# Two heads' score matmuls on separate row halves of the array, with the maxima matmuls regrouped

### What does this kernel compute?

```python
# first layer, on layernorm(x); the second differs in how q is made and in gates on its output
q = (x @ Wq.T + bq).reshape(b, s, 16, 8)
k = (x @ Wk.T + bk).reshape(b, s, 16, 8)
v = (x @ Wv.T + bv).reshape(b, s, 16, 8)
w = jnp.einsum('bshd,bzhd->bhsz', q, k) / jnp.sqrt(8.)
w = jax.nn.softmax(w, axis=-1)
vw = jnp.einsum('bhsz,bzhd->bshd', w, v).reshape(b, s, 128)
x = x + vw @ Wo.T + bo
```

### Which lines change?

The zeros go. The query and key tiles hold each head on its own half of the rows, and a scores matmul reads 50 rows (48 and the two of the maximum) starting at row 0 or row 64. The maxima matmuls read 24 rows of the same tiles, so the maxima's own tiles `MXQ` and `MXK`, their loads and the zero fills are gone; the tiles have three buffers in place of two. The four maxima matmuls of a step go by halves of keys first and heads second (head 0, head 1, head 0, head 1), where before they went head by head. The values matmuls read `VA` itself, not a copy loaded for each pair. All pairs are written out, with no loop on the chip.

```diff
-        STQ = sb("STQ", [128, 2, 2, S], BF16)
-        STK = sb("STK", [128, 2, S], BF16)
-        MXQ = sb("MXQ", [128, 2, 2, S], BF16)
-        MXK = sb("MXK", [128, 2, S], BF16)
-        VR = sb("VR", [128, 2, VPAIR])
+        STQ = sb("STQ", [128, BUFS, S], BF16)
+        STK = sb("STK", [128, BUFS, S], BF16)
...
-            def maxima(pm, u, qt, it):
-
-                if qt == 0 and isinstance(pm, int) and pm == 0:
-                    pe.wait_ge(ld_queries, 4 * 16)
-                    pe.wait_ge(ld_first, 8 * 16)
-                elif qt == 0:
-                    pe.wait_ge(ld_mx[u], 64 * (it + u))
-                for hh in range(2):
-                    wait(pe, mx_taken, 2 * TILES * pm + 2 * qt + hh - 1)
-                    for kh in range(2):
-                        here = slice(kh * HALF, (kh + 1) * HALF)
-                        last = nc.tensor.matmul(MX[:, hh, here], MXQ[:, u, hh, qt * 128:(qt + 1) * 128],
-                                                MXK[:, u, here], start=True, stop=True)
-                    last.then_inc(mx_ready, 1)
+            def maxima(pm, qt):
+
+                u = pm % BUFS
+                if qt == 0:
+                    if pm == 0:
+                        pe.wait_ge(ld_queries, 4 * 16)
+                        pe.wait_ge(ld_first, 8 * 16)
+                    elif pm == 1:
+                        pe.wait_ge(ld_second, 4 * 16)
+                    else:
+                        pe.wait_ge(ld_st[u], 64 * (pm // BUFS + 1))
+                for kh in range(2):
+                    here = slice(kh * HALF, (kh + 1) * HALF)
+                    for hh in range(2):
+                        rows = slice(HEAD_ROWS * hh, HEAD_ROWS * hh + MROWS)
+                        if kh == 0:
+                            wait(pe, mx_taken, 2 * TILES * pm + 2 * qt + hh - 1)
+                        done = nc.tensor.matmul(MX[:, hh, here], STQ[rows, u, qt * 128:(qt + 1) * 128],
+                                                STK[rows, u, here], start=True, stop=True)
+                        if kh == 1:
+                            done.then_inc(mx_ready, 1)
...
-                    nc.tensor.matmul(score_bank(p, s, j), STK[:, u, s * 128:(s + 1) * 128],
-                                     STQ[:, u, hh, half * HALF:(half + 1) * HALF],
-                                     start=True, stop=True).then_inc(st_ready, 1)
+                rows = slice(HEAD_ROWS * hh, HEAD_ROWS * hh + CROWS + 2)
...
+                nc.tensor.matmul(score_bank(p, s, j), STK[rows, u, s * 128:(s + 1) * 128],
+                                 STQ[rows, u, half * HALF:(half + 1) * HALF],
+                                 start=True, stop=True).then_inc(st_ready, 1)
...
-                    last = nc.tensor.matmul(PV[32 * g:32 * g + VROW, :], VR[:, u, v:v + VROW],
+                    last = nc.tensor.matmul(PV[32 * g:32 * g + VROW, :], VA[:, p, v:v + VROW],
...
+                    scores(p, s, 0)
+                    scores(p, s, 1)
+                    for ahead, qt in due(p, s):
+                        if p + ahead < ALL_PAIRS:
+                            maxima(p + ahead, qt)
+                    scores(p, s, 2)
+                    scores(p, s, 3)
...
-            nc.vector.memset(STQ[:].bitcast(F32), 0.0).then_inc(fill_ready, 1)
```

More of the change, by code:

```diff
@@ L30 @@
 MROWS = 3 * DH
+HEAD_ROWS = 64
+BUFS = 3
+SCORE_HEADS = (0, 1, 0, 1)
 MAIN_PARTS = {"q": (0, 0, 1), "k": (1, 0, 0)}
@@ L91, in at_step @@
 def at_step(work, p, s):
-    return work.get((p, s), []) if isinstance(p, int) else []
+    return work.get((p, s), [])
 def extra_at(p, s):
-    return [EXTRA[p, s]] if isinstance(p, int) and (p, s) in EXTRA else []
+    return [EXTRA[p, s]] if (p, s) in EXTRA else []
 def extras_before(p, s=0):
@@ L105, in last_tile @@
 def last_tile(p, s, turning=False):
-    if not isinstance(p, int):
-        return None
     turned = (p if s >= TURN_STEP and not turning else p - 1, TURN_STEP)
@@ L113, in due @@
 def due(p, s):
-    if not isinstance(p, int) or p not in FIRST_STEPS:
+    if p not in FIRST_STEPS:
         return [(1 + (s + AHEAD) // TILES, (s + AHEAD) % TILES)]
@@ L234, in moe_attention_program @@
         small_ready = sem("small_ready")
-        ld_mx = [sem(f"ld_mx{u}") for u in range(2)]
-        ld_st = [sem(f"ld_st{u}") for u in range(2)]
+        ld_second = sem("ld_second")
+        ld_st = [sem(f"ld_st{u}") for u in range(BUFS)]
         ld_m = [sem(f"ld_m{u}") for u in range(2)]
@@ L265, in moe_attention_program @@
         g_dve, g_act, out_ready, out_stored = sem("g_dve"), sem("g_act"), sem("out_ready"), sem("out_stored")
[L267 to L276, removed]
         def xb_use(p, s):
@@ L285, in wait @@
         def wait(eng, s, value):
-            if not isinstance(value, int) or value > 0:
+            if value > 0:
                 eng.wait_ge(s, value)
@@ L295, in wide @@
         def wide(p, s):
-            return isinstance(p, int) and (p, s) >= (ALL_PAIRS - 2, TURN_STEP)
+            return (p, s) >= (ALL_PAIRS - 2, TURN_STEP)
         def score_bank(p, s, j):
@@ L306, in load_first @@
                     if MAIN_PARTS[kind][c] == part:
-                        rows = slice(64 * hh + DH * c, 64 * hh + DH * (c + 1))
+                        rows = slice(HEAD_ROWS * hh + DH * c, HEAD_ROWS * hh + DH * (c + 1))
                         head = slice(DH * hh, DH * (hh + 1))
-                        to, source = ((MXQ[rows, 0, hh, :], QB[head, part, :]) if kind == "q" else
-                                      (MXK[rows, 0, :], KB[head, 2 - part, :]))
+                        to, source = ((STQ[rows, 0, :], QB[head, part, :]) if kind == "q" else
+                                      (STK[rows, 0, :], KB[head, 2 - part, :]))
                         eng.dma_start(to, source).then_inc(ld_queries if (kind, part) == ("q", 0) else ld_first, 16)
@@ L336, in _, with load, load_shift, store_result @@
                     sp.dma_start(R[:, :], wrow.to_broadcast([128, R_WIDTH])).then_inc(w_loaded, 16)
-            def load_max(p, u):
+            def load(p, done, lo=0, hi=COMBOS):
+                u = p % BUFS
                 for hh in range(2):
[L341 to L345, removed]
-                for hh in range(2):
[L348 to L354, removed]
+                    rows = slice(HEAD_ROWS * hh + DH * lo, HEAD_ROWS * hh + DH * hi)
+                    heads = slice(DH * (2 * p + hh), DH * (2 * p + hh + 1))
+                    sp.dma_start(STQ[rows, u, :], qc[lo:hi, heads, :]).then_inc(done, 16)
+                    sp.dma_start(STK[rows, u, :], kc[lo:hi, heads, :]).then_inc(done, 16)
+            def load_shift(p):
                 for hh in range(2):
                     for part in range(2):
[L358 to L362, removed]
+                        r = HEAD_ROWS * hh + CROWS + part
+                        sp.dma_start(STQ[r:r + 1, p % BUFS, :], NB[TILES * hh:TILES * (hh + 1), p % 2, part, :])\
+                          .then_inc(ld_m[p % 2], 16)
+            def store_result(p):
                 for hh in range(2):
@@ L365, in store_result, with pair @@
                         g = 2 * hh + qh
[L366 to L374, removed]
-                    sp.wait_ge(evac, p)
[L376 to L380, removed]
+                        sp.dma_start(os_[2 * p + hh:2 * p + hh + 1, qh], E[32 * g:32 * g + VROW, p % 2, :])\
+                          .then_inc(e_store[p % 2], 16)
+            def pair(p):
+                if p + 2 < ALL_PAIRS:
+                    if p > 0:
+                        sp.wait_ge(st_ready, 4 * TILES * p)
+                    if (p + 2) % PAIRS == 0:
+                        g = (p + 2) // PAIRS
+                        sp.wait_ge(main_stored, MAIN * g)
+                        sp.wait_ge(rest_stored, REST * g)
+                    load(p + 2, ld_st[(p + 2) % BUFS])
+                if p > 0:
+                    sp.wait_ge(evac, p)
+                    store_result(p - 1)
+                if p + 1 < ALL_PAIRS:
                     sp.wait_ge(nm_ready, p + 2)
-                    load_shift(1 - u)
-            sp.wait_ge(fill_ready, 2)
+                    load_shift(p + 1)
+            sp.wait_ge(fill_ready, 1)
             for kind, part, there in (("k", 0, k_first), ("q", 1, q_second), ("k", 1, k_second)):
@@ L391, in _ @@
             sp.wait_ge(first_main, MAIN)
-            load_max(1, 1)
-            sp.wait_ge(fill_ready, 4)
+            load(1, ld_second, 0, 3)
             sp.wait_ge(q_third, 1)
@@ L398, in _ @@
             sp.wait_ge(first_rest, REST)
-            sp.wait_ge(v_ready, 2)
-            load_scores(0, 0)
+            load(0, ld_st[0], 3, COMBOS)
+            load(1, ld_st[1], 3, COMBOS)
             sp.wait_ge(nm_ready, 1)
             load_shift(0)
[L403 to L416, removed]
+            for p in range(ALL_PAIRS - 3):
+                pair(p)
             sp.wait_ge(wl_zero, 1)
@@ L423, in _ @@
```

(149 more changed lines are left out.)

### Where does the old version spend its time?

How to read it: one execution, slowest core, us unless ns; L and a number is a source line. 1 busy time by engine, 2 the same in 40 slices (tenths; PEclk the granted TensorE clock), 3 DMA queues, 4 the chain that set the end, 5 groups by cost and what they waited for, 6 DMA issues and landing times.

```text
span 846.2 us, 13658 instructions
## 1 busy us (share of the span) xinstructions
PE 799.0 (94%) x4400; PEld 250.3 (30%) x4400; DVE 684.6 (81%) x803; ACT 602.6 (71%) x1128; POOL 140.8 (17%) x115
## 2 busy tenths in 40 slices
PE   4679999999999999999999999999999999999994
PEld 2222222222222333322222333332222222222222
DVE  5898888888888977888888887888888888888657
ACT  4357677777777676677777777677777777777791
POOL 3390000000001138260000134660000200000000
PEclk9699999999999999999999999999999999999997
DMA  3423111111002110041112210133111201110020
GB/s 92 167 94 120 36 36 36 31 31 34 23 27 81 43 36 27 19 177 36 36 36 64 61 30 10 36 103 116 31 33 34 78 27 35 36 36 26 27 73 25
DMA packets 30101, 44.48 MB, mean 53 GB/s; under 512 B 6088, under 2 KB 14312, under 8 KB 30052
## 3 DMA queue, kind: packets, MB, share of 16 engines
q1 hardware_dynamic: 26132, 30.79, 12.4%
q0 software_dynamic: 3920, 13.04, 4.5%
HBM read 24.89 MB, written 16.11 MB: 48 GB/s over the span
## 4 chain that ended last, share of the span: by engine, by line
PE 82%; DVE 9%; ACT 5%; issue 2%; DMA 1%; POOL 0%; SPq 0%; ACTq 0%; DVEq 0%
PE PV L517 28%; PE ST L504 26%; PE MX L460 22%; DVE NM L787 4%; ACT PT L652 3%; ACT E L667 2%; PE XB L560 1%; DVE RDEN L1005 1%; PE XB L491 1%; PE ST L557 1%; DVE stats L867 1%; PE XB L565 1%; PE XB L578 1%; PE XB L585 1%; DVE Z L1026 0%
## 5 line engine op out<-in xcount | busy, mean ns | idle before, releaser
L787 DVE TENSOR_REDUCE NM<-MX 128x1 f32<-128x1024 f32 x512 | 601.8, 1218 | 124.4 <-PE MX L460 121.2
L652 ACT ACTIVATE PT<-ST 128x512 f32<-128x512 f32 x1002 | 545.2, 597 | 198.1 <-PE ST L504 196.1
L504 PE MATMUL ST<-STQ,STK 128*128 128x512 bf16 x1002 | 315.5, 384 | 1.3 <-ACT PT L652 0.9
L460 PE MATMUL MX<-MXK,MXQ 128*128 128x512 bf16 x1024 | 269.1, 384 | 14.4 <-DVE NM L787 7.9
L517 PE MATMUL PV<-PT,VR 128*9 128x512 f32 x2048 | 267.7, 594 | 6.5 <-ACT E L667 6.5
L504 PEld LDWEIGHTS ST<-STQ,STK 128*128 128x128 bf16 x1002 | 82.2, 97 | 295.5 <-ACT PT L652 243.7
L460 PEld LDWEIGHTS MX<-MXK,MXQ 128*128 128x128 bf16 x1024 | 99.0, 98 | 142.5 <-DVE NM L787 21.4
L1115 POOL DMA_DIRECT2D ON<-head_sums x6 | 3.3, 549 | 364.7 <-DMA head_sums<-E 195.0
L517 PEld LDWEIGHTS PV<-PT,VR 128*9 128x9 f32 x2048 | 31.3, 88 | 68.0 <-issue 66.4
L1084 POOL TENSOR_TENSOR RN<-N,half_neg 128x64 f32<-128x64 f32 x4 | 42.2, 10562 | 35.5 <-ACT N L704 35.5
L667 ACT COPY E<-PV 128x512 f32<-128x512 f32 x32 | 19.0, 592 | 1.4 <-PE PV L517 1.4
(11 more groups left out here) (139 smaller groups left out, 270.1 us busy)
## 6 DMA issues: line engine op xcount, KB each, us to landing
STQ<-q_parts SPq DMA_DIRECT2D x64, 96.0 KB
STK<-k_parts SPq DMA_DIRECT2D x64, 96.0 KB
MXQ<-q_parts SPq DMA_DIRECT2D x62, 48.0 KB
MXK<-k_parts SPq DMA_DIRECT2D x62, 48.0 KB
VR<-VA SPq DMA_DIRECT2D x32, 72.0 KB
q_parts<-QB POOLq DMA_DIRECT2D x9, 256.0 KB, 3.2
q_parts<-QB POOLq DMA_DIRECT2D x3, 768.0 KB, 6.4
k_parts<-KB POOLq DMA_DIRECT2D x9, 256.0 KB, 4.0
```

The costliest lines, as they stand in the source:

```text
L460: last = nc.tensor.matmul(MX[:, hh, here], MXQ[:, u, hh, qt * 128:(qt + 1) * 128], MXK[:, u, here], start=True, stop=True)
L504: nc.tensor.matmul(score_bank(p, s, j), STK[:, u, s * 128:(s + 1) * 128], STQ[:, u, hh, half * HALF:(half + 1) * HALF], start=True, stop=T ...
L652: nc.scalar.activation(PT[:, s % 2, j, :], score_bank(p, s, j), ACT.Exp)\
L787: nc.vector.tensor_reduce(NM[:, u, c:c + 1], MX[:, hh, :], AX.X, ALU.max, negate=True)\
```

### What were the times without the change?

| what | value |
|---|---|
| median time of three runs | 848.58 us |
| span of the profiled execution | 846.2 us |
| TensorE matmul (PE) busy | 799.0 us (94%), 4400 matmuls |
| VectorE (DVE) busy | 684.6 us (81%) |
| ScalarE (ACT) busy | 602.6 us (71%) |
| chain of work that ended last, by engine | PE 82%, DVE 9%, ACT 5% |
| maxima reductions on DVE | 512 of mean 1218 ns; 121.2 us of idle ahead of them, ended by the maxima matmuls |
| exponentials on ACT | 1002 of mean 597 ns; 196.1 us of idle ahead of them, ended by the scores matmuls |

### What happened to the run time?

The kernel now needs 5.9% more time.

The changed kernel took 902.43 us (median; 893.09 to 939.58) beside 849.31 us for the kernel before in the same rounds. The ratio is 1.059, 95% interval 1.053 to 1.066: 6% slower. This kernel's runs spread more than those of before, and the mean granted clock of TensorE goes with the time: 0.906 in the run of 893.09 us, 0.892 in that of 900.91 us, which is the profiled one, and 0.829 in the slowest. Before it was 0.984.

What follows compares the result with a forecast made beforehand. VectorE was to bound the loop: 245 steps at 2.95 us gain 19 us, later steps about 3, fills 2, groups ahead lose some 6; 848.6 - 18 = about 831, taken as 835 us, 8 in 10 between 808 and 870.

Steps and rivals of the forecast that it cites:

- TensorE loses most of a microsecond per step and no longer sets the pace. VectorE does: Loop step: if the row halves of the maxima matmuls overlap, VectorE replaces TensorE as the bound.
- the 2.88 us forecast: Middle loop step: VectorE reduces for 2.36 us, then waits about 0.52 us for one trip through TensorE.
- The new order takes VectorE's double buffering away: Each loop step: VectorE finishes both heads, then waits about 0.52 us, as head 0's last matmul stands behind head 1's wait.
- TensorE will have room: Loop's projections, turned maxima and waits: of about 0.17 us a step some 0.07 stays; 723 us for 742, gain 19.
- The groups ahead of the loop lose some 6: Maxima groups before the loop, where VectorE runs without a gap: the new order loses 11 x 0.5, some 6 us.
- The rival of the prediction: Loop: row halves don't overlap, gap 0.70 us, TensorE still full, about 875 us; no own chance, slower at all 0.30.

### Why was the prediction wrong?

The forecast was 835 us, 808 to 870; measured were 902.43 us.

**The main cause, left out altogether: the granted clock.** The prediction added up prices of single operations, nearly all read where the clock is full, and put the clock itself at nothing: it did not ask whether the clock would stay there. In the changed kernel TensorE ran at half clock (1.2 GHz, not 2.4) from near 23 to about 153 us, but for some 7 us, and for some 30 us at each of the two changes of layer (where the second layer's projections run, once for each batch). ScalarE copies `PV`, the sums of the values matmuls, once for each pair of heads, and these copies mark the pairs. The first copy came at 102.36 us in place of 86.24, and the six pairs after it in those stretches grew by 5 to 8 us each: together 52.3 of the 53.3 us by which the last copy came later. (6.7 of the 16.1 us at the start passed ahead of the loop and may have other reasons, see below.) Pairs at full clock took 23.32 us, as before (23.27 to 23.35).

That the clock is the cause is shown by adding work: with 53 matmuls of 128 rows put in whose results are thrown away, the mean clock was 0.964 in place of 0.892 and the kernel took 869.60 us, 31 us less. That splitting the rows brings it about is shown by undoing and doing parts: with the scores alone back on 128 rows, and all else of the change kept, it took 865.06 us and the clock stayed up at the changes of layer, but for a short dip (0.91 from 320 to 340 us) at the first; the kernel before took 852.61 us with only the scores on half rows and 859.71 us with only the maxima on 24 rows. The two halves cost 0.55% and 1.4% alone and 5.9% with the rest of the change: the clock of the long stretches went only when both were made. Not run was the changed kernel with the maxima alone back on 128 rows. Nor do the runs tell whether the number of rows counts as such or the shorter work of matmuls that overlap.

**"TensorE loses most of a microsecond per step and no longer sets the pace. VectorE does": wrong.** The prediction took it that with TensorE's work cut VectorE would bound the step. The matmuls did overlap (four maxima in 0.79 us, were 1.03). The step stayed at 2.86 us; that this is close to the 2.88 us forecast is luck, since another chain sets it. This piece of the chain that ended last, of the kernel after at full clock, shows it (start, duration, what):

```profile
451.47 1.08 ACT PT L606 x2
452.56 0.05 issue
452.60 0.39 PE ST L464
452.99 0.97 PE PV L477 x8
453.96 0.37 PE ST L464 x2
454.33 1.08 ACT PT L606 x2
```

Two exponentials, the fourth scores matmul (it waits for the second exponential to free its bank), the values matmuls behind it, the next step's first scores: 1.08 + 0.05 + 0.39 + 0.97 + 0.37 = 2.86 us. Splitting rows shortened none of it: from the starts of the first exponentials to those of the next step it is 2.86 us after and 2.87 before. The profile before held this chain too, behind TensorE's own sum of the same length:

```profile
409.96 1.08 ACT L652 ACTIVATE PT<-ST 128x512 f32<-128x512 f32 x2 [0.48 <-PE ST L504]
...
411.10 0.10 PEld L504 LDWEIGHTS ST<-STQ,STK 128*128 128x128 bf16 x1 [0.37 <-ACT PT L652]
...
411.42 1.04 PE L517 MATMUL PV<-PT,VR 128*9 128x512 f32 x8
...
412.40 0.60 PE L504 MATMUL ST<-STQ,STK 128*128 128x512 bf16 x2
...
412.83 1.08 ACT L652 ACTIVATE PT<-ST 128x512 f32<-128x512 f32 x2 [0.48 <-PE ST L504]
```

From 409.96 to 412.83 is 2.87 us, and the weight load at 411.10 waits for ScalarE. The prediction looked at TensorE and VectorE and not at this wait. (That this chain sets the pace is read from the trace; no run shortened one of its links to see the step follow.) That VectorE does not set the pace is shown by giving its double buffering back in the changed kernel: still 23.32 us a pair, still 0.50 us idle ahead of a pair of reductions.

**"The new order takes VectorE's double buffering away": the mechanism is right, and it binds on full rows.** The prediction had VectorE wait in each step for a trip through TensorE, since the matmul that completes head 0 stands behind one that waits for head 1. With only the order changed in the kernel before, VectorE idled 0.70 us a step, as the prediction worked out for two matmuls one behind the other, a pair took 24.45 us (23.3 before), and the kernel 886.58 us at a clock of 0.981. On half rows this loop of VectorE and TensorE is not longer than the chain above: a pair at full clock took 23.32 us with either order.

**"TensorE will have room" for the projections and turned maxima, worth 19 us: wrong.** These other matmuls stand between the values and the next scores, in the chain above (the matmul that turns a pair's maxima round for the query tile takes 0.21 us of it), so that the freed time lies elsewhere. Pairs with turned maxima alone took 23.32 us as before, and pair 9, the first with projections, 26.55 us at full clock where it took 25.98.

**"The groups ahead of the loop lose some 6": about the right size, but the order is not shown to be the reason.** The loop's first exponential started at 63.38 us in place of 56.71, 6.7 us later. With only the order changed in the kernel before it came 5.3 us later (62.04), which is the prediction's reason at work; but with the old order put back in the changed kernel it still came 5.1 us later (61.82), and with only the maxima on 24 rows 2.4 us (59.07). So the parts don't add up, and how order, rows and half clock share these 6.7 us was not taken apart. The other 9.4 of the 16.1 us at the start fell in the first pair, at half clock. With the added matmuls that pair won 7.5 of them back (first exponential at 63.45 us, first copy at 94.92).

**The rival of the prediction** (row halves that don't overlap, 875 us) named the right side for a wrong reason: they overlap, and pairs at full clock grew no longer.

### What carries over to other kernels?

When matmuls are packed into row halves, look at the granted clock of every stretch, first of all after a stall of TensorE and in stretches of short matmuls: here it fell there, stayed at half, and cost some 46 of the 53 us lost. And before one engine's work is cut, follow the waits of the others around one step; two chains of 2.86 and 2.87 us ran side by side here, and cutting one was worth nothing.

### What did the runs show of the hardware?

TensorE's busy time in the records does not tell whether the clock will be granted: it stood at half for 21.00 us with 21.00 us busy (84 matmuls), and at full in the kernel before with 19.34 of 21.00 us busy (110 matmuls). The Trainium skill, "TensorE: Matmul & The Clock Gate", Part 1, says that the default is throttled "and activity releases the throttle", with two levels. The traces agree on the levels (0.50 and 1.00), but 21.00 us busy without a gap, with scores and maxima on part of the rows, did not release it here. Where the border lies, these runs don't show. The same instructions can get different clocks: two runs of the changed kernel took 893.09 and 903.95 us at mean clocks of 0.906 and 0.891.
